# Layer 1 cross attention: head norms and bf16 split in one stage, v projected in the bridge, first loads of the attentions spread over queues

## What was changed

The stages head_norm and project_split become one, head_split. It first multiplies the weights and the biases of q and k by the matrix that takes the mean of each head away, so that the projection gives centred values. The variances of four work items go into 32 partitions each of one tile, and one root and one reciprocal serve the four; a matmul spreads the result back over the partitions. The 0.25 of q goes into its norm weights. v is projected in the bridge x1, which has four yp buffers in place of six. In every attention the first k operands are issued from ScalarE's queue, and TensorE waits for the constants only ahead of the first exponentials; in the attention with a key row, GpSimd sets the rows of ones, the loads of the first head go ahead, and the blank memset comes later on GpSimd.

```diff
-    TPB, YB, PR, VB = (2, 2, 2, 2) if jobs else (2, 6, 0, 0)
+    TPB, YB, PR, VB = (2, 2, 2, 2) if jobs else (2, 4, 0, 2) if v_job is not None else (2, 6, 0, 0)
...
             if g < NB:
                 order.append(("finish", g))
+                interleave([], quarter_of(free_v, g))
             if g > 0:
...
-def project_split(nc, tag, jobs, v_job):
...
-        n_consts = 3 + 4 * (mode == "row") + 2 * (mode == "rel") + 2 * (mode == "tri")
+        n_consts = 3 + 2 * (mode == "rel") + 2 * (mode == "tri")
...
+        def side(eng, dst, src, order, sem, h):
+            head = src[bass.ds(h * DH, DH), :, :]
+            eng.dma_start(dst[0:3 * DH, :], head.rearrange("d t n -> (d t) n")).then_inc(sem, 16)
+            for n, t in enumerate(order):
+                eng.dma_start(dst[(3 + n) * DH:(4 + n) * DH, :], head[:, t, :]).then_inc(sem, 16)
...
                 def load_exp(h, b):
                     at_least(sp, scored, (h - 1) * NC)
-                    operands(q_exp[b], k_exp[b], head_in[b], h)
+                    side(sp, q_exp[b], q_dram, (0, 1, 0), head_in[b], h)
+                    if known(h) > 0:
+                        side(sp, k_exp[b], k_dram, (1, 2, 2), head_in[b], h)
                     if mode == "rel":
...
                 def load_max(h, b):
                     if known(h) >= 2:
                         sp.wait_ge(filled, maxima_end(h - 2))
-                    operands(q_max[b], k_max[b], max_in[b], h)
+                    side(sp, q_max[b], q_dram, (0, 1, 0), max_in[b], h)
+                    if known(h) > 0:
+                        side(sp, k_max[b], k_dram, (1, 2, 2), max_in[b], h)
...
+                load_max(0, 0)
+                if mode == "row":
+                    for k in k_max:
+                        sp.dma_start(k[PAIRS:PAIRS + 1, :], key_row).then_inc(key_in, 16)
+                load_max(1, 1)
                 if mode == "row":
                     sp.wait_ge(consts, n_consts)
-                    for k in k_max + k_exp:
-                        sp.dma_start(k[PAIRS:PAIRS + 1, :], key_row).then_inc(key_in, 16)
-                load_max(0, 0)
-                load_max(1, 1)
+                    for k in k_exp:
+                        sp.dma_start(k[PAIRS:PAIRS + 1, :], key_row).then_inc(key_exp_in, 16)
                 load_exp(0, 0)
...
-                pe.wait_ge(consts, n_consts)
                 if mode == "row":
-                    pe.wait_ge(key_in, 64)
+                    pe.wait_ge(ones_in, 2)
+                    pe.wait_ge(key_in, 32)
...
+                        if k == 0:
+                            pe.wait_ge(consts, n_consts)
+                            if mode == "row":
+                                pe.wait_ge(ones_in, 4)
+                                pe.wait_ge(key_exp_in, 32)
...
+                side(act, k_max[0], k_dram, (1, 2, 2), max_in[0], 0)
+                side(act, k_exp[0], k_dram, (1, 2, 2), head_in[0], 0)
                 per_head(body_and_loads)(act)
...
-                if mode == "row":
-                    for q in q_exp + q_max:
-                        dve.memset(q[PAIRS:PAIRS + 1, :], 1.0).then_inc(consts, 1)
...
-                if blank is not None:
-                    pool.memset(blank[:, :, :], 0.0).then_inc(blank_set, 1)
+                if mode == "row":
+                    for q in q_max + q_exp:
+                        pool.memset(q[PAIRS:PAIRS + 1, :], 1.0).then_inc(ones_in, 1)
+                    pool.wait_ge(ones_in, 4)
                 for b in range(2):
...
                 copy_v(0, 0)
+                if blank is not None:
+                    pool.memset(blank[:, :, :], 0.0).then_inc(blank_set, 1)
                 split_max(0)
...
-def head_norm(nc, tag, jobs, group_mean, eps_cell):
...
+def head_split(nc, tag, jobs, eye, group_mean, spread, eps_cell):
+    RAW, CEN, SQ, R = 3, 12, 8, 4
+    LAG = 8
...
+        work = []
+        for n, j in enumerate(jobs):
+            items = [(n, j, f, lo, hi) for f in range(FT) for lo, hi in cols_of(j[2])]
+            work += sorted(items, key=lambda i: i[3] - i[4])
...
+        STEPS = range(NI + LAG + 3)
...
+                for n, j in enumerate(jobs):
                     for k in range(FT):
+                        for f in range(FT):
+                            last = pe.transpose(wide[n][:, (k * FT + f) * P:(k * FT + f + 1) * P],
+                                                j[0][:, k, f * P:(f + 1) * P], eye)
+                    last.then_inc(w_turned, 1)
+                pe.wait_ge(made, 2)
+                for n, j in enumerate(jobs):
+                    pe.wait_ge(w_kept, n + 1)
+                    for k in range(FT):
+                        for f in range(FT):
+                            last = pe.matmul(wide[2 + n][:, (k * FT + f) * P:(k * FT + f + 1) * P],
+                                             across[n][:, k, f, :], centre[:, :], start=True, stop=True)
+                    last.then_inc(w_centred, 1)
+                    pe.matmul(var[:, n * FT:(n + 1) * FT], centre[:, :], j[3][:, :], start=True,
+                              stop=True).then_inc(b_centred, 1)
+                def project(n):
+                    w, j, f, lo, hi = work[n]
+                    pe.wait_ge(w_ready, w + 1)
+                    if n >= RAW:
+                        pe.wait_ge(sq_in, n - RAW + 1)
+                        pe.wait_ge(cen_in, n - RAW + 1)
+                    for k in range(FT):
+                        last = pe.matmul(raw[n % RAW][:, 0:hi - lo], wc[w][:, k, f * P:(f + 1) * P],
+                                         cols_at(j[1], k, lo, hi), start=k == 0, stop=k == FT - 1)
+                    last.then_inc(done, 1)
+                def variance(q):
+                    pe.wait_ge(sq_in, 4 * q + 4)
+                    if q >= 1:
+                        pe.wait_ge(rooted, q)
+                    else:
+                        pe.wait_ge(b_ready, len(jobs))
+                    for i in range(4):
+                        n = 4 * q + i
+                        w = work[n][4] - work[n][3]
+                        last = pe.matmul(var[32 * i:32 * i + 32, 0:w], mean32[:, :], sq[n % SQ][:, 0:w], start=True,
+                                         stop=True, tile_position=(0, 32 * i))
+                    last.then_inc(var_in, 1)
+                def widen(q):
+                    pe.wait_ge(inverted, q + 1)
+                    if q >= 1:
+                        pe.wait_ge(scaled, 4 * q)
+                    for i in range(4):
+                        n = 4 * q + i
+                        w = work[n][4] - work[n][3]
+                        last = pe.matmul(wide[i][:, 0:w], spread[32 * i:32 * i + 32, :], inv[q % 2][32 * i:32 * i + 32, 0:w],
+                                         start=True, stop=True, tile_position=(32 * i, 0))
+                    last.then_inc(spread_in, 1)
+                for s in STEPS:
+                    if s < NI:
+                        project(s)
+                    if s % 4 == 0 and 0 <= s // 4 - 1 < NQ:
+                        variance(s // 4 - 1)
+                    if s % 4 == 2 and 0 <= s // 4 - 1 < NQ:
+                        widen(s // 4 - 1)
             @block.scalar
             def _(act):
+                for n in range(len(jobs)):
+                    act.wait_ge(w_turned, n + 1)
+                    act.activation(across[n][:, :, :, :].rearrange("p k f n -> p (k f n)"), wide[n][:, :],
+                                   ACT.Copy).then_inc(w_kept, 1)
+                for n in range(len(jobs)):
+                    act.wait_ge(w_centred, n + 1)
+                    act.activation(wc[n][:, :, :].rearrange("p k n -> p (k n)"), wide[2 + n][:, :],
+                                   ACT.Copy).then_inc(w_ready, 1)
+                def centred(n):
+                    w, j, f, lo, hi = work[n]
+                    c = hi - lo
+                    act.wait_ge(done, n + 1)
+                    act.wait_ge(b_ready, w + 1)
+                    if n >= CEN:
+                        act.wait_ge(first, n - CEN + 1)
+                        act.wait_ge(resid, n - CEN + 1)
+                    act.activation(cen[n % CEN][:, 0:c], raw[n % RAW][:, 0:c], ACT.Identity, bias=bc[w][:, f:f + 1],
+                                   scale=1.0).then_inc(cen_in, 1)
+                    if n >= SQ:
+                        act.wait_ge(var_in, (n - SQ) // 4 + 1)
+                    act.activation(sq[n % SQ][:, 0:c], raw[n % RAW][:, 0:c], ACT.Square, bias=bc[w][:, f:f + 1],
+                                   scale=1.0).then_inc(sq_in, 1)
+                def root(q):
+                    act.wait_ge(var_in, q + 1)
+                    if q >= 2:
+                        act.wait_ge(inverted, q - 1)
+                    act.activation(dev[q % 2][:, :], var[:, :], ACT.Sqrt, bias=eps_cell[:, 0:1],
+                                   scale=1.0).then_inc(rooted, 1)
+                def head(n):
```

(177 more changed lines are left out.)

30 lines of the change are left out of this document (removed).

## The program it belongs to

```python
def _L1_xattn_ref(x, y, padding_mask, Wq, bq, Wkv, bkv, qn_w, qn_b, kn_w, kn_b, Wo, bo):
    NUM_HEADS = 16
    EPS = 1e-06

    def _ln(t, w, b):
        mu = jnp.mean(t, axis=-1, keepdims=True)
        var = jnp.mean(jnp.square(t - mu), axis=-1, keepdims=True)
        return (t - mu) * jax.lax.rsqrt(var + EPS) * w + b
    ...
    q = (x @ Wq.T + bq).reshape(b, s1, h, d)
    kv = (y @ Wkv.T + bkv).reshape(b, s2, 2, h, d)
    k, v = (kv[:, :, 0], kv[:, :, 1])
    q = _ln(q, qn_w, qn_b) * scale
    k = _ln(k, kn_w, kn_b)
    attn = jnp.einsum('bihd,bjhd->bhij', q, k)
    attn = jnp.where(padding_mask[:, None, None, :], attn, -jnp.inf)
    p = jax.nn.softmax(attn, axis=-1)
    ctx = jnp.einsum('bhij,bjhd->bihd', p, v).reshape(b, s1, c)
    return ctx @ Wo.T + bo

x = _layernorm(x + _L0_attn_ref(...))    # a0: relative bias, causal
x = _layernorm(x + _L0_xattn_ref(...))   # x0: cross attention, 1601 keys
x = _layernorm(x + _L0_ffn_ref(...))     # f0
x = _layernorm(x + _L1_attn_ref(...))    # a1: causal
x = _layernorm(x + _L1_xattn_ref(...))   # x1: cross attention, padding mask
x = _layernorm(x + _L1_ffn_ref(...))     # e1: experts
```

## Baseline

| what | before |
| --- | --- |
| device time, median of 3 | 3210.28 us |
| the profiled execution's own time | 3215.84 us |
| its span | 3214.1 us |
| PE busy | 2724.1 us (85%) |
| DVE busy | 2262.6 us (70%) |
| ACT busy | 1930.2 us (60%) |
| POOL busy | 273.4 us (9%) |

### One profiled run, no edit

One profiled execution on the slowest core, in us unless ns is written; L12 is line 12 of the kernel. 1 busy time (PEld: TensorE's weight loads), 2 busy tenths in 40 slices (PEclk: granted clock), 3 DMA queues, 4 the chain that ended last, 5 costly groups with the idle time before them and its releaser, 6 DMA issues. The chain is left out here.

```text
span 3214.1 us, 97457 instructions
## 1 busy us (share of the span) xinstructions
PE 2724.1 (85%) x39150; PEld 1522.6 (47%) x39150; DVE 2262.6 (70%) x4451; ACT 1930.2 (60%) x3651; POOL 273.4 (9%) x504
## 2 busy tenths in 40 slices
PE   6799999869999999565197999996559999999495
PEld 3367777633444444332162666653214444443374
DVE  3777888558999996246737989944779999993203
ACT  5266666634887888436442777773407888787212
POOL 2000000021000000003212000000111000000101
PEclk9699999977999999878596999998859999999698
DMA  3362222131111111100014222200113112110243
GB/s 113 98 186 67 63 69 63 74 86 37 38 40 52 37 37 29 45 0 0 0 54 113 70 62 70 63 12 0 43 54 86 38 37 55 37 37 11 75 144 121
DMA packets 120552, 186.51 MB, mean 58 GB/s; under 512 B 32453, under 2 KB 89702, under 8 KB 120186
## 3 DMA queue, kind: packets, MB, share of 16 engines
q1 hardware_dynamic: 114362, 161.57, 17.8%
q10 hardware_dynamic: 4288, 15.21, 1.4%
q0 software_dynamic: 1536, 4.20, 0.5%
HBM read 147.83 MB, written 32.24 MB: 56 GB/s over the span
## 5 line engine op out<-in xcount | busy, mean ns | idle before, releaser
L990 ACT ACTIVATE x1a_probs<-x1a_scores 128x512 f32<-128x512 f32 (+1 forms) x832 | 439.0, 599 | 169.4 <-PE x1a_scores L868 166.2
L990 ACT ACTIVATE x0a_probs<-x0a_scores 128x512 f32<-128x512 f32 (+1 forms) x832 | 438.6, 599 | 155.7 <-PE x0a_scores L868 152.7
L1044 DVE TENSOR_REDUCE x1a_max_part<-x1a_ring 128x1 f32<-128x512 f32 x768 | 481.6, 683 | 46.1 <-PE x1a_ring L852 29.2
L1044 DVE TENSOR_REDUCE x0a_max_part<-x0a_ring 128x1 f32<-128x512 f32 x768 | 481.5, 683 | 40.5 <-PE x0a_ring L852 23.4
L990 ACT ACTIVATE c_mask<-a0a_scores 128x512 f32<-128x512 f32 (+3 forms) x640 | 322.5, 535 | 192.9 <-PE a0a_scores L876 130.6
L990 ACT ACTIVATE a1a_probs<-a1a_scores 128x512 f32<-128x512 f32 (+3 forms) x640 | 311.9, 535 | 134.3 <-PE a1a_scores L881 79.7
L852 PE MATMUL x1a_ring<-x1a_k_max,x1a_q_max 97*32 97x512 bf16 (+1 forms) x4096 | 344.5, 351 | 33.9 <-DMA x1a_k_max<-kx_parts 33.3
L852 PE MATMUL x0a_ring<-x0a_k_max,x0a_q_max 96*32 96x512 bf16 (+1 forms) x4096 | 343.3, 351 | 18.9 <-DMA x0a_k_max<-kx_parts 18.3
L868 PE MATMUL a0a_scores<-a0a_q_exp,a0a_k_exp 99*32 99x512 bf16 (+3 forms) x2560 | 352.8, 352 | 7.0 <-DMA a0a_q_exp<-a0a_max_row 4.6
L852 PE MATMUL a0a_ring<-a0a_k_max,a0a_q_max 96*32 96x512 bf16 (+3 forms) x2560 | 322.2, 370 | 17.1 <-DMA a0a_band_m<-band_lines 14.5
L868 PE MATMUL x1a_scores<-x1a_q_exp,x1a_k_exp 100*32 100x512 bf16 (+1 forms) x3264 | 323.6, 382 | 8.9 <-DMA x1a_q_exp<-x1a_max_row 4.6
(11 more groups left out here) (354 smaller groups left out, 4210.7 us busy)
## 6 DMA issues: line engine op xcount, KB each, us to landing
e1x_w<-in_L_ffn_W_dram SPq DMA_DIRECT2D x16, 1024.0 KB, 8.4
c_mask<-in_mask_1x1xSxS_ff_dram ACTq DMA_DIRECT2D x4, 3202.0 KB, 21.1
q_parts<-a_parts SPq DMA_DIRECT2D x48, 128.0 KB, 1.8
k_parts<-a_parts SPq DMA_DIRECT2D x48, 128.0 KB, 1.8
a0a_q_max<-q_parts SPq DMA_DIRECT2D x16, 192.0 KB, 3.0
a0a_q_max<-q_parts SPq DMA_DIRECT2D x48, 64.0 KB, 2.8
a0a_k_max<-k_parts SPq DMA_DIRECT2D x16, 192.0 KB, 3.2
a0a_k_max<-k_parts SPq DMA_DIRECT2D x48, 64.0 KB, 2.9
```

What stands on the lines that cost most here:

```text
L990: act.activation(probs[(b * NG + g) % 2][kt - kts[0]][0:rows, lo:hi], scores[score_bank(n, b)][0:rows, lo - base:hi - base], ACT.Exp).then ...
L1044: dve.tensor_reduce(max_part[:, at, c:c + 1], bank[:, 0:w], op=ALU.max, axis=AX.X).then_inc(emptied, 1)
```

## Forecast, written ahead of the run

The prediction took VectorE to bound the head norms, in a stretch where stages hold everything up. Its sum was 3210 - 60 (fused stage) + 3 (v in bridge) - 14 (x1a) - 5 (other attentions) = 3134 us, range 3119 to 3150 us.

## Timing with the edit

Faster: a run takes 2.2% less time than it did.

The changed kernel takes 3140.05 us, the median of 4 runs (3134.66 to 3143.18), against 3210.11 us before in the same comparison (3209.47 to 3214.53). The ratio is 0.9776, with a 95% interval from 0.976 to 0.9791: about 70 us, or 2.2%, faster. The profiled execution has a span of 3141.4 us, 72.7 us less than the one before. Two executions of the kernels in the experiments, of 9609.8 and 3414.19 us, lie far from all others, and the ratios leave them out.

A forecast was written before the change was run, and what follows sets the result against it.

The forecast's parts named there:

- The bound: Head norms: VectorE limits them, busy 74.35 of 102 us, of which 48.1 us are 16 reciprocals.
- The fused stage: Head norms and split together: about 80 us in place of 140, 60 us less.
- the forecast of 42: Fused stage: ScalarE loses one pass and does four roots for sixteen, leaving it about 42 us.
- 12 us of drain and handovers: Fused stage: 12 us of drain and handovers counted within its total of about 80 us.
- v in the bridge: Bridge x1: the 16.5 us of v projection mostly fill TensorE's gaps there, adding 3 us.
- x1a's first matmul: Start of x1a: first matmul about 6 us after the stage begins, not 20.3 us; 14 us less.
- The other three attentions: Starts of the three other attentions: four issues of k, about 1.8 us, leave the chain; 5 us less together.
- Two rivals of my own: Attention starts, from the experiments: loads of exponentials' keys, or second head's q, delay the first matmul; no chance given.
- the large term: Head norms: four reciprocals remain of 16, about 13.5 us in place of 48.1 us on VectorE.

## Looking back

### Why the prediction was right

The main cause of the 70 us is VectorE's work in the head norms, above all its reciprocals. With the reciprocals alone made cheap in the old kernel it took 40 us less (3172.8 us); with twelve of the sixteen put back into the new one, 46 us more (3186.01 us). The two stages that held them went from 140.0 to 77.55 us. The rest of those 62.4 us comes from centring in the weights, products in runs, the split beside the norms and v elsewhere, which no run took apart.

- The bound was named as VectorE, busy 74.35 of 102 us in the norm stage, 48.1 us of it in reciprocals. This held: 41.7 us less of VectorE's work made the two stages 41.3 us shorter.
- The fused stage was put at about 80 us, 60 less. It is 77.55, 62.4 less. VectorE has 44.7 us (forecast 43). ScalarE has 39.3 us; the forecast of 42 doesn't follow from its own terms, since a pass of 10.7 us and twelve roots of 0.62 us off 53.3 leave about 35; but the sum did not rest on it. The setup takes 5.9 us until the first projection (forecast 8), the first four items another 17.8 us until they are scaled (16). How the rest is made up was missed: 12 us of drain and handovers were forecast behind 43 us of VectorE's work, and the drain alone is 28 us, with TensorE all but done and ScalarE waiting 10.0 us for stores, while a good part of VectorE's work (17.3 us) falls into it. That the total fits is in part luck.
- v in the bridge was to cost 3 us. This step failed, in its sign: the bridge got 3.9 us shorter. The prediction saw that v's matmuls fill gaps, and missed what the full gaps do to the granted clock, 1.00 and not 0.80: the 64 matmuls of the output projection kept TensorE busy for 14.88 us and not 18.04. With v left out of the bridge it took 2.8 us longer, at 0.84, for less work. The other 1.1 us is chance: the trace before happened to begin the bridge at a clock of 0.50 and the one after at 1.00. The Trainium skill describes this in "TensorE: Matmul & The Clock Gate", section "What's actually happening": the clock follows how busy the array has recently been. The traces agree: TensorE was busy 34.66 of 41.0 us with v, at 1.00, and 27.59 of 43.8 us without it, at 0.84.
- x1a's first matmul was to come 14 us earlier, 6 us after the stage's begin. It comes 12.6 us earlier, at 7.6 us. Here the mechanism held; the term is short by the cost of the second queue, for with all keys on SyncE's queue it is 6.1 us.
- The other three attentions were to begin 5 us earlier together, as four issues of k leave the chain. This step failed outright: they begin 3.7 us later. The prediction took 1.8 us of issue time off the chain and held the time from issue to landing for fixed. It is not: in x0a the last load that counts was issued 1.8 us earlier with two queues and landed 5.7 us after its issue in place of 2.3. With the keys put back on SyncE's queue in all four attentions, the beginnings are 6.2 us shorter and the kernel takes 3132.94 us, 7 us less than as changed. Two rivals of my own fell for x0a and a1a: it is not the keys for the exponentials (with them behind the rest on SyncE's queue, x0a still needed 7.07 us and a1a 7.5) and not the second head's loads (with those held back, 7.07 and 7.3 us). In a0a and x1a the keys for the exponentials do count, for 1.1 and 0.7 us. Loads side by side on two queues took 0.214 us per packet against 0.145. The Trainium skill, "DMA: Bandwidth & Descriptors", section "Issuing engines are not separate DMA queues", says that issuing from several engines saves only the sequencer's time. The measurement differs: with two queues each beginning took 1.4 to 1.7 us more than with one. Why stays open.
- 2.6 us more fell in code that both kernels share. That code takes between 2983.4 and 2990.2 us over the eight traces taken, so this is within what executions differ by.

The misses nearly cancel: 7 us gained in the bridge against 9 us lost at three beginnings. That they cancel is luck; the large term, VectorE's reciprocals, was right by its mechanism. So the sum, 3134 us, was 6 us off, within the range of 3119 to 3150 us.

### What to carry to other kernels

Where a slow operation on VectorE runs on tiles whose rows hold the same value many times over (here 3.35 us for each tile of 128 x 512, packed or not), pack the rows that are distinct into one tile and spread the result afterwards; here the twelve reciprocals that this saved cost 46 us when they were put back. Work for TensorE that is moved into its gaps can pay twice, since the granted clock of the matmuls around it rises. And issues moved to a second queue are no gain until the trace shows the transfers landing earlier; look at when the last load that is needed lands, not at when it is issued.

### What the runs showed of the hardware

- One queue beat two for the same 684 KB: 5.5 us to the first matmul of x0a against 7.07 us, with small loads landing after 2.5 to 2.9 us against 4.8 to 5.1 us, and packets of the two kernels (2.4 and 2.2 KB each) taking 0.145 us of their engine against 0.214 us. The reason was not found.
- TensorE's matmuls took longer behind a longer wait. In the changed kernel the eight spreading matmuls took 1.14 us behind a wait of 2.0 us, at a granted clock of 1.00, and 2.09 us behind one of 4.5 us, at 0.50; with sixteen reciprocals they took 2.09 us behind 12.0 us. There the stage's clock was 0.67 in place of 0.77, and 40 us of added work cost 46 us; how much of the difference is the clock was not taken apart.
- Useful matmuls in TensorE's gaps made the others faster: from its second group of transposes on, the bridge took 36.1 us with v's 52 matmuls in it and 38.9 us without them.
